# Row loads of v with 96 instead of 128 partitions in a criss-cross attention kernel

### Which function is being tuned?

```python
N, C, H, W = (8, 512, 96, 96)
q = einsum('nchw,oc->nohw', x, wq) + bq      # 64 channels
k = einsum('nchw,oc->nohw', x, wk) + bk      # 64 channels
v = einsum('nchw,oc->nohw', x, wv) + bv      # 512 channels
e_row = einsum('ncyx,ncyi->niyx', q, k)
e_col = where(diag, -1e30, einsum('ncyx,ncix->niyx', q, k))
attn = softmax(concatenate([e_row, e_col], axis=1), axis=1)
a_row, a_col = attn[:, :w], attn[:, w:]
out = einsum('niyx,ncyi->ncyx', a_row, v) + einsum('niyx,ncix->ncyx', a_col, v)
x = gamma * out + x
# whitening: covariance of each group of 16 channels over all pixels,
# shrinkage, Cholesky, inverse, and its product with every pixel
```

### What was edited?

Row loads (`o == 0`) of the 78 later groups read 96 pixels of each row into 96 partitions, 384 KB instead of 512 KB. The first four loads of an image (`k < 4`) had this form already, and so did the early groups. Column loads from the fifth on stay at 128 memory rows and partitions; the 32 beyond the 96 that are used come from the next channel block or from a zeroed pad.

```diff
@@ -400,7 +400,7 @@
                     elif k == 4:
                         for u in range(2):
                             sp.wait_ge(v_stored[u], n * (8 * NT) + (8 * NT + 16))
-                    parts = H if k < 4 else P
+                    parts = H if k < 4 or o == 0 else P
                     lines = (v_rows, v_cols)[o](cc, g, parts)
                     sp.dma_start(vin[k % VS][0:parts, :, :], lines).then_inc(v_loaded[k % VS], 16)
```

### Where does the old version spend its time?

One profiled execution on the slowest core, in us unless ns is written; L12 is line 12 of the kernel. 1 busy time (PEld: TensorE's weight loads), 2 busy tenths in 40 slices (PEclk: granted clock), 3 DMA queues, 4 the chain that ended last, 5 costly groups with the idle time before them and its releaser, 6 DMA issues.

```text
span 5106.8 us, 98165 instructions
## 1 busy us (share of the span) xinstructions
PE 4542.7 (89%) x41538; PEld 3621.0 (71%) x41538; DVE 3168.3 (62%) x3975; ACT 2240.8 (44%) x2943; POOL 1340.1 (26%) x1068
## 2 busy tenths in 40 slices
PE   8998999899989999899989998999889998677776
PEld 5777777877778677877777777777786777433333
DVE  6746784678557765677467846775567656533333
ACT  3543364336543554345433653365434543333332
POOL 2640064104620263016400551046202630000000
PEclk9999999999999999999999999999999999899999
DMA  7689858995889678976898589957896789599999
GB/s 242 196 246 370 291 172 262 339 351 169 248 288 364 202 228 271 365 257 192 243 362 298 172 261 321 354 182 240 288 361 215 220 262 378 229 428 428 427 427 406
DMA packets 928162, 1475.10 MB, mean 289 GB/s; under 512 B 42576, under 2 KB 784496, under 8 KB 895984
## 3 DMA queue, kind: packets, MB, share of 16 engines
q1 hardware_dynamic: 713360, 977.99, 57.2%
q10 hardware_dynamic: 214368, 490.83, 25.8%
HBM read 975.81 MB, written 455.12 MB: 280 GB/s over the span
## 4 chain that ended last, share of the span: by engine, by line
PE 58%; DMA 20%; DVE 13%; ACT 3%; issue 2%; POOL 2%; SPq 1%; ACTq 0%; DVEq 0%
PE pair L1014 25%; DMA att<-y_dram 10%; PE bank L1045 10%; PE pair L1104 7%; DMA xs<-v_dram 4%; DVE qk L808 3%; PE misc L1124 3%; PE bank L1114 3%; DMA vbuf<-v_dram 2%; PE misc L1069 2%; PE bank L1155 2%; DVE att L812 2%; PE bank L1030 2%; PE pair L1155 2%; PE misc L1030 2%
## 5 line engine op out<-in xcount | busy, mean ns | idle before, releaser
L474 POOL TENSOR_TENSOR xs<-xt,xs 128x512 fp32r<-128x512 f32 x576 | 858.8, 1492 | 2700.8 <-ACT xs L539 2699.8
L1014 PE MATMUL pair<-wv_hi,xs 128*128 128x512 f32 x4608 | 1497.6, 397 | 53.3 <-POOL xs L474 38.1
L1014 PEld LDWEIGHTS pair<-wv_hi,xs 128*128 128x128 f32 x4608 | 868.5, 188 | 263.7 <-POOL xs L474 38.5
L1014 PE MATMUL pair<-wv_lo,xs 128*128 128x512 f32 x2304 | 901.2, 391 | 0.0
L808 DVE SCALAR_TENSOR_TENSOR qk<-pair,cst,qk 128x768 f32<-128x768 f32 x624 | 633.4, 1016 | 365.0 <-PE pair L1104 364.0
L539 ACT CAST xs<-xt 128x512 fp32r<-128x512 f32 x576 | 377.1, 656 | 884.7 <-PE pair L1014 861.3
L751 DVE SCALAR_TENSOR_TENSOR vbuf<-pair,cst,vbuf 128x512 f16<-128x512 f32 x576 | 404.6, 744 | 274.7 <-ACT vbuf L546 274.5
L975 DVE TENSOR_SCALAR att<-pair,cst 128x384 f32<-128x384 f32 x384 | 237.1, 618 | 459.0 <-PE pair L1155 459.0
L680 ACT ACTIVATE ytr<-bank,cst 128x512 f16<-128x512 f32 x384 | 261.5, 686 | 582.4 <-PE misc L1126 361.4
L1045 PE MATMUL bank<-att,wqk 128*128 128x384 f32 x1536 | 500.4, 487 | 0.0
L1014 PEld LDWEIGHTS pair<-wv_lo,xs 128*128 128x128 f32 x2304 | 435.2, 189 | 82.7
(11 more groups left out here) (146 smaller groups left out, 6923.7 us busy)
## 6 DMA issues: line engine op xcount, KB each, us to landing
att<-x SPq DMA_DIRECT2D x192, 768.0 KB, 6.1
xt<-x SPq DMA_DIRECT2D x288, 512.0 KB, 4.5
v_dram<-vbuf ACTq DMA_DIRECT2D x288, 512.0 KB, 4.7
qk<-x SPq DMA_DIRECT2D x192, 768.0 KB, 8.6
y_dram<-qk ACTq DMA_DIRECT2D x192, 768.0 KB, 7.9
out<-att ACTq DMA_DIRECT2D x128, 1152.0 KB, 18.7
att<-y_dram SPq DMA_DIRECT2D x120, 1152.0 KB, 18.0
vbuf<-v_dram SPq DMA_DIRECT2D x208, 512.0 KB, 8.8
```

The lines of the kernel that those rows point to most:

```text
L474: pool.tensor_tensor(xs[:, q, 1, :, :], xt[:, t % 2, :, q::SUB], xs[:, q, 0, :, :].bitcast(F32), ALU.subtract).then_inc(xs_lo, 1)
L1014: last = nc.tensor.matmul(pair[:, t % 2, q, :], lhs, rhs, start=i == 0, stop=i == len(terms) - 1)
```

### How long did it take before?

| | before |
|---|---|
| time, median of three runs | 5111.4 us |
| lowest and highest | 5108.85, 5111.58 us |
| profiled execution | 5108.54 us |
| its span | 5106.8 us |
| busy: TensorE, VectorE, ScalarE, GpSimd | 89%, 62%, 44%, 26% |
| mean granted TensorE clock | 0.974 |
| moved by DMA | 1475.10 MB, mean 289 GB/s |

### What was predicted before the run?

The prediction took transfers of v, not TensorE, to bound the kernel where the change acts. Likeliest saving 20 x 8 x 0.04 = 6 us, 20 at best, gave an expected 5105 us, range 5065 to 5138 us.

### Did it help?

Run time went up by 1.2%.

The change made the kernel slower: 5171.07 us median of four runs (5164.78 to 5171.58), against 5110.12 us for the kernel before (median of four). The ratio is 1.0118, with a 95% interval of 1.01 to 1.0135, so about 61 us are lost although 27 MB less are moved. That is above the predicted range. The profiled execution's span grew from 5106.8 to 5169.5 us.

A forecast was written before the change was run, and what follows sets the result against it.

The forecast's parts named there:

- the predicted range: Whole kernel: 5065 to 5138 us around an expected 5105 us.
- transfers of v bound the aggregation: Where the change acts: transfers of v, not TensorE, bound the kernel; single waits of 9.86, 13.58 and 9.10 us.
- the 72 us that the prediction had worked out: Row loads in the transfer-bound stretch: saving if 290 GB/s stayed, 20 x 8 x 0.45 us, less what TensorE then bounds.
- 160 loads at 0.45 us: 20 loads in each of eight images, each shortened by 131 KB / 290 GB/s.
- a narrow load would not keep the wide rate: Existing 96-partition loads, first four of an image: 234 GB/s against 290 wide, 1.68 us a load against 1.81.
- about 20 of the 26 loads per image: Narrowed row loads said to fall into the stretch that transfers bound, about 1538 to 1605 us of one image.
- between 0.13 us and nothing: Saving per row load there: likeliest 20 x 8 x 0.04 = 6 us in all, 20 at best.
- 1.5 us in which narrow loads alone were in the queue: Stretch among an image's first four loads: full engines at 234 GB/s, second half near 215, giving 1.68 to 1.83 us.
- the waits from 1538 to 1605 us: One image's chain through loads of v: 9.86, 13.58 and 9.10 us waiting for landings; afterwards TensorE work alone.
- The way to the other side: Beside y stores and x loads, slower narrow packets delay those too: 0.15 us for each of 160 loads, about 5135 us.
- the chances: Whole kernel: 0.36 faster by over 0.2%, 0.36 within 0.2%, 0.28 slower by over 0.2%.
- the quiet stretch: Part of the trace with a 96-partition load alone in the queue, 234 GB/s, used to price narrow loads.

### Why was the prediction wrong?

The main cause of the measured loss is which partitions a row load writes: 96 adjacent ones instead of all 128. Each DMA packet then takes longer, so that a quarter fewer bytes save little or nothing, and loads of 128 partitions that stand between the narrow ones are slowed as well. The same 384 KB and 768 packets per load, written to 128 partitions (six rows instead of eight), gave 5030.45 us; written to 96 partitions they gave 5171.07 us. That is 141 us between programs whose DMA totals agree to the packet. The two read somewhat different addresses, but that is not it: 24 loads from the same addresses took 35.22 us into 64 adjacent partitions and 24.67 us into every second one of 128. TensorE's granted clock, 0.963 instead of 0.974, is not the cause: TensorE's part of the chain of waits fell by 18 us, and that of the transfers rose by 63 us.

Point by point:

- That transfers of v bound the aggregation was right. Cutting bytes without touching the partitions made the kernel 78 us faster than before, beside the 72 us that the prediction had worked out for an unchanged 290 GB/s. That they are so near is in part luck: the prediction counted 160 loads at 0.45 us, and the 78 us come from all 208, 0.38 us each.
- That a narrow load would not keep the wide rate was right, and the existing narrow loads showed it: 234 GB/s over a short stretch, 240 GB/s in steady bursts. In steady bursts with nothing else in the queue a load cost 1.64 us narrow and 1.81 us wide, so a narrow one alone does save 0.17 us.
- The step that failed is the one that carried this price over to "about 20 of the 26 loads per image", a saving of "between 0.13 us and nothing" each. It was taken from 1.5 us in which narrow loads alone were in the queue. In the stretch that bounds the kernel, residual loads of 768 KB stand between the row loads. In a burst of that kind without stores, 16 narrow and 8 large loads took 53.66 us, where 16 wide and 8 large took 46.10 us: 7.6 us lost, with landing times of 12.4 us for both kinds. The changed kernel shows the same: among the row loads of the third channel block a 512-byte packet of v takes 42 ns instead of 30, a packet of a residual load 346 ns instead of 255, and a stretch with nearly the same TensorE work takes 40 us at 286 GB/s instead of 34 us at 355, with the DMA engines full in both.
- The loss stands where this mixture stands. In the image that the prediction looked at, that is from about 1510 to 1578 us of the kernel before, so it begins ahead of the waits from 1538 to 1605 us on which the prediction rested. From the first row load of the third block to the first of the fourth (24 loads) the changed kernel needs 74.2 us per image (127.6 less 53.4) instead of 67.4, which is 6.8 us, or 54 us in eight images. With only the last block's row loads narrow, among which one residual load per image is left instead of five, the kernel took 5113.52 us against 5110.18.
- The way to the other side was named (slower narrow packets hold up the other transfers) but priced too low, at 0.15 us for each of 160 loads, 24 us, ending at 5135 us. No row stood behind the 0.15 us. The measured loss over 208 loads is 0.29 us each (61 / 208), and it is not spread evenly. Both the range and the chances leaned on the quiet stretch.

What stays open: with stores spread evenly beside the mixture, narrow and wide bursts were within 1.2 us of each other, while the kernel, which has such stores, still loses; its packets are slowed about as much as in the burst without stores. The reason may be that its stores come only as results do, and these wait for the loads; no run isolated it. Nor is it shown on which of the 16 engines or SBUF ports the narrow transfers meet. The Trainium skill, "DMA: Bandwidth & Descriptors", section "Back-pressure in remote DMA", says of transfers between cores that stalled writes into a saturated SBUF port stall the source engine's other queues too. Here the residual loads, whose packets are slowed from 255 to 346 ns, share the queue with the narrow ones, and the stores of the other queue were hardly slowed (238 and 246 ns).

### What carries over to other kernels?

A load of fewer adjacent partitions is not cheaper in proportion, and can make the whole queue slower: where DMA bounds, try first to keep 128 partitions, even with bytes that nobody reads, and to save bytes along the free dimension. Price a transfer form in the mixture in which it will run, not in a quiet stretch of the trace: the burst of row loads alone had the sign wrong for this kernel (41.34 us narrow, 45.41 wide), and the burst with large loads between them had it right (53.66 and 46.10), though with stores beside them it showed next to no difference (60.29 and 61.08). Full engines with a falling GB/s, and a longer mean time of packets that the change does not touch, are the sign that a form costs more than its bytes.

### What did the runs show of the hardware?

- 112 partitions were worse than both 96 and 128: 5218.73 us in the kernel, and 46.41 us for 24 loads alone, against 41.34 and 45.41 us.
- 64 partitions taken as every second one loaded at about 290 GB/s, 64 adjacent ones at 201, from the same addresses. So it is not the number of partitions alone.
- Narrow loads slowed packets of loads into 128 partitions in the same queue (254 to 333 ns in the burst, 255 to 346 in the kernel), but hardly those of stores in another queue (238 to 246).
- With 4 KB runs the narrow form was slower in absolute time even alone: 37.16 against 33.51 us for 24 loads, at some 269 against 411 GB/s.
- Wide loads in runs of 512 bytes ran at 290 GB/s, whether they brought six rows or eight; those in runs of 4 KB at 411.
